# Attention passes of a graph network: coefficients and column numbers in PSUM, three-part lookups added up on TensorE

### Which function is being tuned?

```python
# relational layer
deg = jnp.maximum(segment_sum(ones_like(dst), edge_type * num_nodes + dst), 1.0)
norm = 1.0 / deg[edge_type * num_nodes + dst]
msg = hw.reshape(N_REL * num_nodes, -1)[edge_type * num_nodes + src] * norm[:, None]
out = segment_sum(msg, dst) + x @ self_weight + bias
...
# attention layer
e = leaky_relu(al_src[src] + al_dst[dst], 0.2)
ex = jnp.exp(e - segment_max(e, dst)[dst])
alpha = ex / (segment_sum(ex, dst)[dst] + 1e-16)
out = segment_sum(h[src] * alpha[:, :, None], dst)
```

### Which lines change?

The column numbers are copied once into a PSUM bank at the start of each attention pass, and the one-hot of L1665 reads them there. The maximum that gives the coefficients is taken twice, once into PSUM and once into the row buffer's last columns; the large product reads the copy in PSUM. Each lookup becomes three matmuls, one for each part, which accumulate in PSUM; DVE's reduction and the tile that it wrote go, and the factor is computed from PSUM directly. The semaphore of the reduction goes with it; the next lookup into the same bank waits for the factor.

```diff
@@ -97,8 +97,8 @@
 def gained(kind, what):
 
     if kind == "pass":
-        out = {"sum_ready": V, "weighted": V, "sums_free": WINDOWS + 2, "onehot_turned": NB, "looked_up": NB, "joined": NB,
-               "factor_made": 2 * NB if what == "norm" else NB, "coef_made": NB, "window_out": WINDOWS if what == "norm" else 2 * WINDOWS}
+        out = {"sum_ready": V, "weighted": V, "sums_free": WINDOWS + 2, "onehot_turned": NB, "looked_up": NB, "factor_made": NB,
+               "relation_made": NB if what == "norm" else 0, "coef_made": NB if what == "norm" else 2 * NB, "window_out": WINDOWS if what == "norm" else 2 * WINDOWS}
         out.update({f"gathered{s}": len(range(s, V, ROW_SLOTS)) * 16 for s in range(ROW_SLOTS)})
         out.update({f"targets_loaded{r}": len(range(r, NB, 3)) * 16 for r in range(3)})
         return out
...
@@ -300,6 +299,9 @@
 
         banks = ps("banks", [P, RING, 512])
         ps_sum, ps_tail, ps_t, ps_v = (banks[:, 2 * k:2 * k + 2, :] for k in range(4))
+
+        coef_ps = banks[:, 6, 0:BATCH * HEADS].rearrange("p (b h) -> p b h", b=BATCH)
+        iota_ps = banks[:, 7, 0:P]
 
         BIAS = {}
         for k, name in enumerate(["L0_gnn_b1", "L0_gnn_b2", "L1_gnn_bias", "L2_gnn_b_self", "L2_gnn_b_neigh",
...
@@ -1054,17 +1056,18 @@
                         if j >= 1:
                             turn_block(j - 1)
                 elif kind == "pass":
-                    values, n_values = parts_of(what), 3 * lookup_values(what)[1]
+                    values, n_values = parts_of(what), lookup_values(what)[1]
                     flat_banks = banks[:, :, :].rearrange("p k c -> p (k c)")
 
                     def look_up(b, s, found):
 
                         if later(b, 2):
-                            pe.wait_ge(sem("joined"), at["joined"] + b - 1)
+                            pe.wait_ge(sem("factor_made"), at["factor_made"] + b - 1)
                         pe.wait_ge(sem("onehot_turned"), at["onehot_turned"] + b + 1)
                         for k in range(BATCH):
-                            last = pe.matmul(banks[:, 4 + s, k * n_values:(k + 1) * n_values], onehot_t[:, s, k * P:(k + 1) * P],
-                                             values[:, bass.ds(found[k], 1), 0:n_values], start=True, stop=True)
+                            for c in range(3):
+                                last = pe.matmul(banks[:, 4 + s, k * n_values:(k + 1) * n_values], onehot_t[:, s, k * P:(k + 1) * P],
+                                                 values[:, bass.ds(found[k], 1), c * n_values:(c + 1) * n_values], start=(c == 0), stop=(c == 2))
                         last.then_inc(sem("looked_up"), 1)
 
                     def sum_rows(b, s, r, turn, found):
@@ -1619,6 +1622,8 @@
                             close_block(j - 2)
                     dve.sem_inc(sem("result_made"), 1)
                 elif kind == "pass":
+                    if what == "att8":
+                        step(dve.tensor_copy(iota_ps, iota_col[:, :]))
                     dve.sem_inc(sem("pass_begun"), 1)
 
                     def of_batch(values, b):
@@ -1633,22 +1638,18 @@
                             dve.wait_ge(sem("looked_up"), at["looked_up"] + b - 1)
                         dve.tensor_scalar(onehot_t[:, s, :], targets_f[:, r, :], iota_part[:, 0:1], None, ALU.is_equal).then_inc(sem("onehot_turned"), 1)
 
-                    def join_look_up(b, s, n_values):
-
+                    def values_of(s, n_values):
+
+                        return banks[:, 4 + s, 0:BATCH * n_values].rearrange("p (b v) -> p b v", b=BATCH)
+
+                    def weigh_onehots(b, s, r, turn):
+
+                        dve.tensor_tensor(rel_hot[:, :, :], iota_rel[:, :, :], of_batch(visit_type, b).unsqueeze(2).to_broadcast([P, BATCH, R]),
+                                          ALU.is_equal).then_inc(sem("relation_made"), 1)
                         dve.wait_ge(sem("looked_up"), at["looked_up"] + b + 1)
-                        dve.tensor_reduce(looked_up[:, :, 0:n_values],
-                                          banks[:, 4 + s, 0:BATCH * 3 * n_values].rearrange("p (b c v) -> p b v c", b=BATCH, c=3), AX, ALU.add
-                                          ).then_inc(sem("joined"), 1)
-                        dve.wait_ge(sem("joined"), at["joined"] + b + 1)
-
-                    def weigh_onehots(b, s, r, turn):
-
-                        dve.tensor_tensor(rel_hot[:, :, :], iota_rel[:, :, :], of_batch(visit_type, b).unsqueeze(2).to_broadcast([P, BATCH, R]),
-                                          ALU.is_equal).then_inc(sem("factor_made"), 1)
-                        join_look_up(b, s, R)
-                        dve.wait_ge(sem("factor_made"), at["factor_made"] + 2 * b + 1)
-                        dve.tensor_tensor(factor[:, :, 0:R], rel_hot[:, :, :], looked_up[:, :, 0:R], ALU.mult).then_inc(sem("factor_made"), 1)
-                        dve.wait_ge(sem("factor_made"), at["factor_made"] + 2 * b + 2)
+                        dve.wait_ge(sem("relation_made"), at["relation_made"] + b + 1)
+                        dve.tensor_tensor(factor[:, :, 0:R], rel_hot[:, :, :], values_of(s, R), ALU.mult).then_inc(sem("factor_made"), 1)
+                        dve.wait_ge(sem("factor_made"), at["factor_made"] + b + 1)
                         dve.tensor_reduce(coef[:, :], factor[:, :, 0:R], AX, ALU.add).then_inc(sem("coef_made"), 1)
                         if later(b, 2):
 
@@ -1662,20 +1663,22 @@
                         if later(b, 2):
 
                             dve.wait_ge(sem("sum_ready"), at["sum_ready"] + b * BATCH - BATCH)
-                        dve.tensor_tensor(onehot[:, s, :, :], iota_col[:, :].unsqueeze(1).to_broadcast([P, BATCH, P]),
+                        dve.tensor_tensor(onehot[:, s, :, :], iota_ps.unsqueeze(1).to_broadcast([P, BATCH, P]),
                                           of_batch(visit_dst, b).unsqueeze(2).to_broadcast([P, BATCH, P]), ALU.is_equal)
-                        join_look_up(b, s, 2 * HEADS)
+                        dve.wait_ge(sem("looked_up"), at["looked_up"] + b + 1)
                         for k in range(BATCH):
                             dve.wait_ge(sem(f"gathered{r * BATCH + k}"), at[f"gathered{r * BATCH + k}"] + turn * 16 + 16)
-                        dve.tensor_tensor(factor[:, :, :], rows_g[:, r * BATCH:(r + 1) * BATCH, HC:ROW], looked_up[:, :, :], ALU.mult).then_inc(sem("factor_made"), 1)
+                        dve.tensor_tensor(factor[:, :, :], rows_g[:, r * BATCH:(r + 1) * BATCH, HC:ROW], values_of(s, 2 * HEADS), ALU.mult
+                                          ).then_inc(sem("factor_made"), 1)
                         dve.wait_ge(sem("factor_made"), at["factor_made"] + b + 1)
+                        dve.tensor_tensor(coef_ps, factor[:, :, 0:HEADS], factor[:, :, HEADS:2 * HEADS], ALU.max).then_inc(sem("coef_made"), 1)
                         dve.tensor_tensor(rows_w[:, s, :, HC:HC + HEADS], factor[:, :, 0:HEADS], factor[:, :, HEADS:2 * HEADS], ALU.max
                                           ).then_inc(sem("coef_made"), 1)
-                        dve.wait_ge(sem("coef_made"), at["coef_made"] + b + 1)
+                        dve.wait_ge(sem("coef_made"), at["coef_made"] + 2 * b + 2)
                         for k in range(0, BATCH, AT_ONCE):
                             dve.tensor_tensor(rows_w[:, s, k:k + AT_ONCE, 0:HC].rearrange("p b (h c) -> p b h c", h=HEADS),
                                               rows_g[:, r * BATCH + k:r * BATCH + k + AT_ONCE, 0:HC].rearrange("p b (h c) -> p b h c", h=HEADS),
-                                              rows_w[:, s, k:k + AT_ONCE, HC:HC + HEADS].unsqueeze(3).to_broadcast([P, AT_ONCE, HEADS, HID]), ALU.mult
+                                              coef_ps[:, k:k + AT_ONCE, :].unsqueeze(3).to_broadcast([P, AT_ONCE, HEADS, HID]), ALU.mult
                                               ).then_inc(sem("weighted"), AT_ONCE)
 
                     weigh = weigh_onehots if what == "norm" else weigh_rows
```

More of the change, by code:

```diff
@@ L204, in gnn_kernel @@
         look_parts = sb("parts", [P, W * 3 * 2 * HEADS], BF16)
-        looked_up = sb("looked_up_values", [P, BATCH, 2 * HEADS])
         factor = sb("factor", [P, BATCH, 2 * HEADS])
@@ L945, in _ @@
             for phase, (kind, what) in enumerate(PHASES):
-                at = {x: before(phase, x) for x in ("weighted", "sums_free", "onehot_turned", "joined", "tile_staged", "tile_copied", "product_copied")}
+                at = {x: before(phase, x) for x in ("weighted", "sums_free", "onehot_turned", "factor_made", "tile_staged", "tile_copied", "product_copied")}
                 at.update({f"gathered{k}": before(phase, f"gathered{k}") for k in range(ROW_SLOTS)})
@@ L1429, in _ @@
             for phase, (kind, what) in enumerate(PHASES):
-                at = {x: before(phase, x) for x in ("sum_ready", "looked_up", "joined", "factor_made", "coef_made", "sums_free",
```

(16 more changed lines are left out.)

### What does the profiler show before the change?

The page is one execution under the profiler, slowest core; times in us unless marked ns, Lnnn a source line. Parts: engine busy times, 40 slices in busy tenths (PEclk is TensorE's granted clock), DMA queues, the critical chain, the costliest instruction groups (busy, mean ns, idle before and its releaser), DMA issues.

```text
span 5542.2 us, 99930 instructions
## 1 busy us (share of the span) xinstructions
PE 3978.5 (72%) x18840; PEld 2931.8 (53%) x18841; DVE 3506.7 (63%) x8759; ACT 936.8 (17%) x2494; POOL 2666.5 (48%) x2488
## 2 busy tenths in 40 slices
PE   6555557995555555495888888875788888884787
PEld 3321115864444444384666666654566666663787
DVE  8969994214444444434777777764577777777698
ACT  8702452020000000023000000002000000001553
POOL 0000000006777777401777777760577777772343
PEclk9979999995555555597999999997899999997899
DMA  2001236752333333262777777760577777772233
GB/s 58 2 2 52 90 117 259 275 203 70 78 77 77 76 76 76 80 261 89 222 220 223 219 221 222 221 192 32 173 221 222 220 220 220 221 221 80 104 129 102
DMA packets 329494, 820.44 MB, mean 148 GB/s; under 512 B 66784, under 2 KB 186544, under 8 KB 316593
## 3 DMA queue, kind: packets, MB, share of 16 engines
q0 software_dynamic: 155136, 489.97, 31.2%
q1 hardware_dynamic: 174257, 329.20, 17.7%
HBM read 748.34 MB, written 70.61 MB: 148 GB/s over the span
## 4 chain that ended last, share of the span: by engine, by line
PE 29%; POOL 25%; issue 20%; DVE 14%; DMA 5%; ACT 5%; DVEq 1%; ACTq 0%; SPq 0%; POOLq 0%
POOL arena L638 25%; PE banks L1084 9%; PE banks L961 7%; DMA arena<-att_table,visit_src 3%; PE banks L1066 3%; PE banks L1125 3%; PE banks L939 3%; DVE arena L1160 2%; DVE arena L1381 2%; DVE arena L1592 1%; DVE x_cur L1426 1%; DVE arena L1595 1%; DVE arena L1676 1%; ACT arena L685 1%; ACT arena L690 1%
## 5 line engine op out<-in xcount | busy, mean ns | idle before, releaser
L1084 PE MATMUL banks<-arena 128*128 128x260 f32 (+1 forms) x8080 | 1997.9, 407 | 326.0 <-issue 193.7
L638 POOL DMA_INDIRECT arena<-att_table,visit_src x1616 | 1726.9, 1069 | 522.6 <-issue 476.7
L1084 PEld LDWEIGHTS banks<-arena 128*128 128x128 f32 x8080 | 1598.5, 220 | 562.6 <-issue 383.5
L638 POOL DMA_INDIRECT arena<-rel_table,visit_rel_row x808 | 768.6, 951 | 1524.2 <-DVEq L1622 1259.4
L1676 DVE TENSOR_TENSOR arena<-arena 128x1024 f32<-128x1024 f32 x808 | 953.8, 1222 | 41.9
L1066 PE MATMUL banks<-parts,arena 128*128 x2424 | 460.0, 195 | 555.0 <-issue 322.5
L1066 PEld LDWEIGHTS banks<-parts,arena 128*128 128x128 bf16 x2424 | 235.1, 98 | 927.2 <-issue 923.1
L794 ACT ACTIVATE arena<-banks 128x260 f32 (+3 forms) x125 | 40.2, 363 | 3200.4 <-PE banks L1084 3200.4
L1639 DVE TENSOR_REDUCE looked_up_values<-banks 128x64 f32<-128x192 f32 (+1 forms) x606 | 191.2, 315 | 529.2 <-PE banks L1066 529.2
L1670 DVE TENSOR_TENSOR factor<-arena,looked_up_values 128x64 f32<-128x64 f32 x404 | 94.1, 233 | 567.2 <-DMA arena<-att_table,visit_src 567.1
L939 PE MATMUL banks<-arena 128*128 128x400 f16 x1184 | 278.6, 344 | 202.5 <-DVE arena L1381 114.0
(11 more groups left out here) (281 smaller groups left out, 3930.4 us busy)
## 6 DMA issues: line engine op xcount, KB each, us to landing
arena<-c_matrix SPq DMA_DIRECT2D x36, 3200.0 KB, 10.7
arena<-visit_rows SPq DMA_DIRECT2D x606, 128.0 KB
arena<-c_matrix SPq DMA_DIRECT2D x28, 1600.0 KB, 7.0
c_matrix<-arena SPq DMA_DIRECT2D x200, 200.0 KB, 1.9
arena<-att_table,visit_src POOLq DMA_INDIRECT x1616
rel_table<-arena SPq DMA_DIRECT2D x26, 512.0 KB, 2.6
att_table<-arena SPq DMA_DIRECT2D x52, 256.0 KB, 2.0
arena<-rel_table,visit_rel_row POOLq DMA_INDIRECT x808
```

Of the source, the lines that this page charges most:

```text
L638: pool.indirect_dma_start(rows_g[:, n % ROW_SLOTS, 0:cols], None, table, bass.IndirectOffsetOnAxis(ap=index[:, n:n + 1], axis=0)).then_inc ...
L1084: last = pe.matmul(flat_banks[:, bass.ds(bank_of[k] + 512 * x, cols)], onehot[:, s, k, :], row, start=False, stop=True, skip_group_check=True)
```

### How long did it take before?

| what | value |
|---|---|
| time, median of 3 runs | 5549.34 us |
| the profiled execution's own time | 5544.04 us |
| its span | 5542.2 us |
| busy: TensorE matmul, weight load | 3978.5 us, 2931.8 us |
| busy: DVE, ScalarE, GpSimd | 3506.7 us, 936.8 us, 2666.5 us |

### What was predicted before the run?

The prediction took TensorE's run-time-addressed lookups to bound the changed passes: (1.36 - 0.26) x 404 = 444 us in attention plus 1.36 x 202 = 275 us in norm, 5549 + 719, about 6260 us, range 5600 to 6800 us.

### Faster or slower?

Slower: a run takes 10.7% more time than it did.

The changed kernel takes 6145.42 us, the median of 4 runs (6142.28 to 6148.15), against 5551.06 us for the kernel before beside it: a ratio of 1.1072, 95% interval 1.1053 to 1.1091. The profiled execution took 6142.77 us with a span of 6140.9 us, against a span of 5542.2 us before: 598.7 us longer.

The account below looks back on a forecast made before the run.

Parts of the forecast that it names:

- The cause: TensorE, all three passes: its sequencer, working out dynamic addresses, paces lookups about 0.32 us apart; four matmuls a batch become twelve.
- The price of an added lookup: TensorE, all three passes: each of eight more lookups costs 0.17 us, between 0.10 and 0.32 us; 1.36 us a batch.
- TensorE's slack in the attention passes: Attention passes: TensorE's sums wait for DVE 0.26 us a batch, taken off the 1.36 us of added lookups.
- The sum: Three passes: 444 us attention plus 275 us norm, added as 5549 + 719, about 6260 us.
- The gathers: GpSimd, attention passes: with one DVE operand in PSUM, a gather could fall from 1066 to 951 ns, 5.0 us a batch.
- the 190 us that freed gathers were to win at most: GpSimd, attention passes: freed gathers could save 0.46 us a batch over 404 batches, 190 us, with TensorE close behind.
- The way to the other side: TensorE's sequencer runs ahead during sums, extra lookups vanish, freed gathers give about 5360 us; chance of faster 0.16.

### Why was the prediction right?

Right in direction and cause, but two terms of the sum were mis-sized. The prediction was 6260 us, in a range of 5600 to 6800 us; the kernel took 6145.42 us, 594 us more than before instead of 711 us more (the prediction's own sum, 5549 + 719, is 6268 us).

**The cause.** The change turns each of the four lookups of a batch into three matmuls whose address depends on the window, known only at run time. In the kernel before, TensorE was already the pace of the norm pass, where GpSimd waited 0.74 us a batch for its sums and the chain of waits from 1700 to 2200 us held nothing but TensorE and its "issue" gaps, and close to the pace of the attention passes. With the two added matmuls of each lookup reading a fixed address, and everything else as in the change, the kernel took 5517.16 us, on a chip where the kernel before took 5537.21 us; the change took 6145.42 us, and on that same chip its three-part lookups alone, with DVE's operands back in SBUF, 6141.13 us. These runs show it: the cost is the eight run-time addresses a batch, and not the matmuls, the weight loads or DVE's operands. That the time passes in TensorE's sequencer, which works the addresses out, is inferred: the register operations recorded on its queue grow by one for each added matmul, and the gaps before the lookups end at no other engine.

**The price of an added lookup**, that is of each of the eight matmuls a batch that the change adds (1616 in the 202 batches of a pass), was taken as 0.17 us, between 0.10 and 0.32 us. Measured, it is 0.129 us: in the norm pass (1244.6 - 1035.7) us / 1616, and in an attention pass, against the run with one matmul per lookup put back, (1302.8 - 1093.7) us / 1616. This term was mis-sized. Its lower bound was also wrong in kind: it was the weight load's 0.096 us, and the run with fixed addresses shows that a further weight load and matmul behind the first add next to nothing to the pace. The register operation recorded for each added lookup lasts about 0.05 us; what fills the rest of the 0.129 us no row shows.

**TensorE's slack in the attention passes** was taken as 0.26 us a batch, its wait for DVE. Measured, it is (1107.0 - 1093.7) us / 202 = 0.066 us. With the operands in PSUM and one matmul per lookup, the gathers no longer held DVE back and the sums' wait for DVE did vanish, but most of their idle time stayed, under the name "issue" (49.5 us in 700 us, where it had been 54.1 us). The wait's releaser told who came last, not by how much.

**The sum** with both sizes: 8 x 0.129 - 0.066 = 0.97 us a batch over 404 attention batches is 390 us, instead of 444 us; 8 x 0.129 = 1.03 us over 202 norm batches is 209 us, instead of 275 us. Together 599 us, which is what the three passes grew by in the trace; the sizes were taken from the same passes, so this agreement is no further test. The two errors partly cancelled, which is luck: the price put in about 199 us too much (8 x 0.041 us over 606 batches), the slack took out about 78 us too much (0.194 us over 404 batches). DVE's reduction, which the change saves, was put at nothing. That held: without it, and with the added matmuls at fixed addresses, the kernel took 5517.16 us, and with it and one matmul per lookup 5513.21 us.

**The gathers** behaved as foreseen: from 1066 to 945 ns on average with one operand of DVE's product in PSUM, and with the operands back in SBUF, beside three matmuls a lookup, 1129 ns. In that last run a gather that began 0.87 us before the end of DVE's products took 1.69 us, and one that was under way when they began 0.95 us. The Trainium skill says in GPSIMD Engine Reference, Specifications, that GpSimd shares its SBUF interfaces with VectorE and contends with DVE instructions that have two SBUF inputs; these rows of the product agree. The change moved an operand of the one-hot as well, and no run moved one of the two alone. But the 190 us that freed gathers were to win at most are not there: with the PSUM operands alone the kernel took 5513.21 us, 24 us less than the 5537.21 us of the kernel before on the same chip, because TensorE's loop of 5.41 us a batch lies right under GpSimd's 5.48 us.

**TensorE's clock** is not the cause. In the norm pass the granted clock was 0.50 (1.2 GHz) in both kernels, 1300 to 2300 us before and 1300 to 2500 us after, and the price of an added lookup was the same 0.129 us there. In the attention pass its granted share of full speed fell from 0.98 to 0.91 between 2900 and 3600 us, but the pace hardly followed, as this piece of the changed kernel's chain of waits shows (start us, length us, what):

```profile
3593.47 5.46 PE banks L1087 x16
3598.93 0.58 PE banks L1069 x12
3599.51 0.43 issue
3599.94 3.77 PE banks L1087 x16
```

This batch's sums took 5.46 us at a granted clock of 0.68 on average, so partly at the lower of the two levels (1.2 GHz); those of the next had 1.00 (2.4 GHz). The twelve matmuls of the lookups then took 0.58 us, as if the sequencer had run ahead meanwhile, and the batch ended after 3599.94 - 3593.47 = 6.47 us, where the next one, with sums of 3.77 us, took 6.37 us.

**The way to the other side** was that the sequencer runs ahead while the sums keep TensorE busy, so that the extra lookups vanish and the freed gathers give about 5360 us. The rows fit a sequencer that runs ahead, but not far enough: behind sums of 3.77 us at the full clock only the first lookup starts without a gap (3603.66 us in the changed kernel, where the sums began at 3599.94 us), and the next follow 0.58 to 0.63 us apart.

### What carries over to other kernels?

Before splitting one short matmul into several, look whether its address is worked out at run time: here each matmul with such an address cost 0.129 us, and one with a fixed address next to nothing. The limit showed as regular "issue" gaps between short instructions, and before the change it stood hidden 0.07 us a batch behind GpSimd, the engine that the chain of waits named. Relieving the named engine alone then brought only the difference, 24 us of a possible 190 us.

### What did the runs show of the hardware that was not expected?

- A matmul of 8 or 16 columns with its weight load, at a fixed address behind one with a run-time address, cost the pass nothing measurable (with eight more of them a batch and without: 1094.1 and 1093.7 us in the first attention pass, with 16 columns, 1037.1 and 1037.0 us in the norm pass, with 8); at a run-time address each cost 0.129 us, though its register operation is recorded with about 0.05 us.
- A slower granted clock (0.68 instead of 1.00 during the sums) cost the loop 0.10 us in a batch whose sums took 1.69 us longer, and an added matmul at a run-time address cost 0.129 us in a pass at 0.50 as in one at 0.91.
- The gather, whose instruction on GpSimd took 945 ns on average with one operand of DVE's product in PSUM, took 1129 ns with both in SBUF when the pass was paced by TensorE, more than the 1066 ns when it was paced by GpSimd. There a gather that began while a product ran took 1.69 us; one already under way took 0.95 us.
